# Attention stage of a graph network: VectorE's work ordered by half, ScalarE's exponentials ahead of its copies of source rows

## The edit

VectorE used to do the scans of both halves, then both adds, then both differences; it now does scan, add and difference of half 0 and then those of half 1. ScalarE used to place the source rows of chunk c+1 and then take the exponentials of chunk c; it now takes the exponentials first.

```diff
             for at in steps(act):
                 c, i, k = at(0)
+                exponentials(c, 0)
+                exponentials(c, 1)
                 if at(1):
                     place_sources(*at(1))
-                exponentials(c, 0)
-                exponentials(c, 1)
                 if at(1):
                     take_spread(*at(1), 0)
                     take_spread(*at(1), 1)
@@
                 v.wait_ge(pen_in[k], (i + 1) * DMA)
-                for u in range(2):
-                    v.wait_ge(x_done, 2 * c + u + 1)
-                    st.did(scan(now[u][:, 1:W + 1], pen[:, k], mxv[:, u, 1], was[u], ALU.add, ALU.max))
+                v.wait_ge(x_done, 2 * c + 1)
+                st.did(scan(now[0][:, 1:W + 1], pen[:, k], mxv[:, 0, 1], was[0], ALU.add, ALU.max))
                 st.wait()
                 st.did(tt(mxv[:, 0, 0], now[0][:, 0:W], pen[:, k], ALU.add))
-                tt(mxv[:, 1, 0], now[1][:, 0:W], pen[:, k], ALU.add).then_inc(pen_read, 1)
                 st.wait()
                 tt(arg[:, 0], mxv[:, 0, 0:2], now[0][:, 1:W + 1].rearrange("p (o x) -> p o x", o=1).to_broadcast([P, 2, W]),
                    ALU.subtract).then_inc(args_in, 1)
+                v.wait_ge(x_done, 2 * c + 2)
+                st.did(scan(now[1][:, 1:W + 1], pen[:, k], mxv[:, 1, 1], was[1], ALU.add, ALU.max))
+                st.wait()
+                tt(mxv[:, 1, 0], now[1][:, 0:W], pen[:, k], ALU.add).then_inc(pen_read, 1)
                 v.wait_ge(pen_read, c + 1)
                 tt(arg[:, 1], mxv[:, 1, 0:2], now[1][:, 1:W + 1].rearrange("p (o x) -> p o x", o=1).to_broadcast([P, 2, W]),
                    ALU.subtract).then_inc(args_in, 1)
```

## The computation

```python
h_src = feat[src][:, :, None]
w_m = (efeat @ W_msg + b_msg).reshape(E, in_f, -1)
w_a = (efeat @ W_attn + b_attn).reshape(E, in_f, -1)
e1, e2 = w_m * h_src, w_a * h_src
seg_max = segment_max(e2, dst)
ex = exp(e2 - seg_max[dst])
denom = segment_sum(ex, dst)
ft = segment_sum(e1 * ex / denom[dst], dst)
return ft.sum(axis=1)
```

## The kernel as it stood

| | before |
|---|---|
| median of 3 runs | 6147.85 us (6147.02 to 6151.58) |
| profiled execution, its own time | 6147.27 us |
| profiled execution, span | 6145.5 us |
| busy over the span: GpSimd (POOL), VectorE (DVE), TensorE (PE), ScalarE (ACT) | 72%, 64%, 47%, 23% |
| between 1200 and 1400 us: POOL, DVE, PE, ACT busy | 157.05, 183.79, 148.34, 85.20 us |
| attention, mean of one: multiplication, running maximum, add of half 0, difference of half 0 | 1219, 1268, 691, 1218 ns |
| attention, mean of one: denominator scan, numerator scan, ratio, part product | 1275, 1256, 682, 682 ns |
| attention, mean of one POOL gather of targets, gather of sources, scatter | 1150, 1160, 1059 ns |

### One profiled run, no edit

One profiled execution on the slowest core, in us unless ns is written; L12 is line 12 of the kernel. 1 busy time (PEld: TensorE's weight loads), 2 busy tenths in 40 slices (PEclk: granted clock), 3 DMA queues, 4 the chain that ended last, 5 costly groups with the idle time before them and its releaser, 6 DMA issues. The chain is left out here.

```text
span 6145.5 us, 56550 instructions
## 1 busy us (share of the span) xinstructions
PE 2895.6 (47%) x11892; PEld 1751.6 (29%) x11892; DVE 3960.9 (64%) x7151; ACT 1407.9 (23%) x3210; POOL 4454.5 (72%) x4040
## 2 busy tenths in 40 slices
PE   0777777777761010101037770001322344449998
PEld 0444444444430010101025550000111222224444
DVE  7999998999887555555547765553444222348886
ACT  1444444444430000000000000000111111125555
POOL 0777777777777888888867757776777577678883
PEclk9999999999999999999999999999999999999999
DMA  5222222222222222222210002222222222255552
GB/s 218 70 54 54 54 54 54 54 54 54 54 45 56 36 28 36 28 36 28 28 10 16 17 19 28 31 31 32 36 30 35 29 36 36 35 138 146 165 148 86
DMA packets 443729, 337.73 MB, mean 55 GB/s; under 512 B 291023, under 2 KB 397760, under 8 KB 443038
## 3 DMA queue, kind: packets, MB, share of 16 engines
q0 software_dynamic: 178432, 81.58, 13.1%
q1 hardware_dynamic: 211192, 232.33, 12.0%
q10 hardware_dynamic: 54054, 23.29, 1.3%
HBM read 190.56 MB, written 152.56 MB: 56 GB/s over the span
## 5 line engine op out<-in xcount | busy, mean ns | idle before, releaser
L614 PE MATMUL p_w<-att_ef,att_w 17*128 17x512 f32 x784 | 704.2, 1075 | 199.7 <-DMA att_ef<-in_ef_t 123.4
L830 POOL DMA_INDIRECT l_nodes<-ms_total,ms_to x392 | 615.9, 1571 | 133.2 <-issue 121.5
L561 POOL DMA_INDIRECT att_xsr<-x_and_h,att_xsi x392 | 450.1, 1148 | 265.9 <-DMA att_xsi<-in_src_s 147.0
L861 PE MATMUL p_ms<-one_only,ms_same_before 128*128 128x49 bf16 x392 | 85.5, 218 | 1072.3 <-DVE ms_same_before L950 1072.3
L570 POOL DMA_INDIRECT att_xdr<-in_x,att_xdi x392 | 448.3, 1144 | 119.5 <-issue 118.9
L1257 POOL DMA_INDIRECT g_rows<-t3a_rows,g_idx x392 | 400.2, 1021 | 173.2 <-issue 121.0
L579 POOL DMA_INDIRECT att_nodes<-att_rows,att_end x392 | 420.2, 1072 | 131.6 <-issue 120.1
L1615 POOL DMA_INDIRECT final_nodes<-fs_rows,end_f x392 | 419.8, 1071 | 119.5 <-issue 119.5
L1257 POOL DMA_INDIRECT g_rows<-t3b_rows,g_idx x392 | 402.2, 1026 | 135.8 <-issue 125.4
L815 POOL DMA_INDIRECT ms_a<-att_nodes,ms_idx x392 | 400.3, 1021 | 138.2 <-issue 104.5
L1257 POOL DMA_INDIRECT gf_rows<-t_rows,gf_idx x392 | 390.2, 995 | 133.7 <-issue 124.7
(11 more groups left out here) (336 smaller groups left out, 7973.3 us busy)
## 6 DMA issues: line engine op xcount, KB each, us to landing
final_nodes<-att_zeros SPq DMA_DIRECT2D x98, 512.0 KB, 2.7
ng_f<-final_nodes SPq DMA_DIRECT2D x56, 896.0 KB, 5.9
ms_srow<-in_src_rows SPq DMA_DIRECT2D x28, 896.0 KB
x_and_h<-ft_row ACTq DMA_DIRECT2D x14, 896.0 KB, 3.6
att_pen<-pen_row SPq DMA_DIRECT2D x98, 128.0 KB, 3.3
t3c_rows<-g_row SPq DMA_DIRECT2D x28, 448.0 KB
fs_rows<-t3c_rows POOLq DMA_DIRECT2D x28, 448.0 KB
ft_x<-in_x SPq DMA_DIRECT2D x14, 448.0 KB
```

The source lines that it names most:

```text
L561: nc.gpsimd.indirect_dma_start(out=xs_rows[:, k, t, :], out_offset=None, in_=d["xh"][:, :], in_offset=bass.IndirectOffsetOnAxis(ap=xs_idx[ ...
L614: mm = nc.tensor.matmul(p_w[u][:, q, :], weights[:, (2 * q + u) * P:(2 * q + u + 1) * P], ef[:, k, :], start=True, stop=True)
L830: nc.gpsimd.indirect_dma_start(out=d["a1"][:, :], out_offset=bass.IndirectOffsetOnAxis(ap=to_idx[:, g, t:t + 1], axis=0), in_=total[:, g, ...
```

## Forecast, written ahead of the run

GpSimd's indirect DMAs were taken to bound attention at 17.0 us a chunk. Two thirds of 78 us for delays behind VectorE instructions, +52 us, gave 6,200 us, range 6,125 to 6,245.

## On the chip

New time over old: 1.0052, so slower.

The changed kernel takes 6180.94 us (median of 5 runs, 6178.65 to 6184.04), the kernel before 6148.44 us in the same comparison: a ratio of 1.0052, 95% interval 1.0039 to 1.0064, so it is slower. The profiled execution has a span of 6176.9 us against 6145.5 us.

The account below looks back on a forecast made before the run.

Parts of the forecast that it names:

- GpSimd sets the pace: Attention stage: GpSimd's twelve indirect DMAs a chunk, one every 1.42 us, make a chunk 17.0 us, 98 chunks about 1,669 us.
- VectorE's saved wait for exponentials: VectorE in attention: most of its 96 us wait goes, about 1.1 us per chunk, which by itself brings nothing.
- The multiplication will follow the source copy by about 3 us instead of 8.5: Attention chunk: VectorE's multiplication starts about 3 us behind ScalarE's source copy instead of 8.5 estimate.
- Four of GpSimd's requests are held: Under scan 0, difference 0, add 1 and a ratio or part product: 2.7 us, a chunk of 17.8 us.
- Two thirds of 78 us: Attention's 98 chunks: likeliest case, two thirds of the way from no change to 78 us more, +52 us.
- the bad phase: Attention: VectorE's shifted work meets four GpSimd requests, 0.8 us more a chunk, 78 us over 98 chunks.
- The chained order: VectorE in attention: unhidden dependencies cost some 0.3 us per chunk, which its slack absorbs.
- The strongest way to the other side: Attention: few collisions, a chunk at VectorE's own 16.3 us, kernel near 6,080 us; faster by over 0.2% given 0.18.

## Review

### Why the prediction was right, and where its size was off

Main cause of the outcome: GpSimd's indirect DMAs, twelve for each chunk of 512 edges, set the pace of attention, and they are held while VectorE runs an instruction with two SBUF inputs. The change gave VectorE another phase against them, so that they are held longer: 13.88 us of GpSimd busy time a chunk after 13.47 us, a chunk of 17.54 us after 17.12 us, 32.5 us in all. With scans, adds and differences reading one operand from PSUM in the changed kernel, at the same lengths, the chunk fell to 16.34 us and the kernel to 6086.27 us; the few GpSimd instructions still held, one a chunk, all lay under ratios and part products, which kept two SBUF inputs. With 0.4 us of useless work ahead of the first scan it fell to 6124.68 us. Neither fits a kernel that is bound by VectorE's work or by its DMA queues.

The Trainium skill, page "SBUF — State Buffer", section "Who interferes with whom", states that a VectorE instruction with two SBUF inputs contends with a GpSimd instruction that reads SBUF. By that rule the instructions under multiplications and under the denominator and numerator scans, which have an operand in PSUM, should be free, and the others held to the end of VectorE's instruction. The traces agree: 0.99 us under the multiplication and 1.97 us under the difference in the kernel before, and in the chunk shown of the changed kernel ends 0.77 to 0.86 us behind the holder. The same section tells of a probe in which `tensor_tensor` did not stall a DMA from GpSimd; for the indirect DMAs here it does, by 1.03 us under the difference (1.97 us after 0.94 us undisturbed), and the measurement decides.

Point by point:

- GpSimd sets the pace, VectorE's saved wait for exponentials is worth nothing by itself: right. The wait for exponentials (75.2 us between 400 and 1600 us before) disappeared, and 96.0 us of waiting for the spread rows took its place.
- The multiplication will follow the source copy by about 3 us instead of 8.5: right, 3.2 us. This comes from ScalarE's half of the change, the exponentials ahead of the source copies: alone it gave 17.56 us a chunk and 6181.53 us. VectorE's half alone, the work ordered by half, gave 17.31 us and 6167.44 us. The kernel before took 6158.15 us beside these two.
- Four of GpSimd's requests are held, by 0.9, 0.7, 0.6 and 0.5 us, 2.7 us a chunk against the 1.9 us of before: the mechanism was right, and this is the term that was mis-sized. The usual chunk has three held, under scan and difference of half 0 and the difference of half 1, in the chunk shown by 0.85, 0.78 and 0.62 us, 2.25 us in all. The source gather expected to be held by the add of half 1 started at 1231.57, within 0.1 us of the gap between scan and add, and passed in 0.99 us. Part products did hold requests, but only in 11 of 68 chunks, two of them each time (1.48 and 1.40 us long). The mean is about 2.4 us a chunk (17.54 us less the 15.1 us of twelve undisturbed ones), so the chunk grew by 0.42 us and not by 0.8, and between 200 and 400 us not at all.
- Two thirds of 78 us, 52 us, was forecast; 32.5 us came. The share of two thirds was a judgement between no change and the bad phase, with no working behind it; that the measured time lies inside the range owes something to it.
- The chained order (scan, add, difference of one half, each needing the one ahead) costs VectorE 0.3 us a chunk, absorbed by its slack: right as to VectorE's own time. It measured 0.39 us, and in the changed kernel VectorE has 1.4 us of idle time a chunk. With VectorE as the pace it shows in full: with the PSUM operands the chained kernel took 37 us more than the unchained one. But the order is not free of effect otherwise: without ScalarE's half it cost 9.3 us, with 1.27 us of VectorE's time idle in each chunk, an effect that the prediction put at nothing.
- The strongest way to the other side, a phase with few collisions and 16.3 us a chunk, was not what the change led to. A phase in which VectorE is the pace does exist: the changed kernel with 0.4 us of extra VectorE work ran at 16.78 us a chunk, with VectorE never waiting for the spread rows. But two or three requests a chunk were held there too, and 16.3 us was reached only with the PSUM operands.

What stays open: why the changed kernel settles where VectorE waits for the gathers and not where GpSimd is drawn along by VectorE. Both exist, and 0.4 us of shift chose between them; the settling itself was not followed. Why VectorE's order alone costs 9.3 us over the kernel before was not taken apart. In its trace the chunk is 0.19 us longer, but the two traces were taken at different times, and the kernel before took 6148.44 us beside the one and 6158.15 us beside the other.

### What to carry to other kernels

Where GpSimd issues indirect DMAs all the time and an instruction of it is sometimes 1.0 and sometimes 2.0 us long, lay its long instructions beside VectorE's: if they end a fixed time after VectorE's (0.74 to 0.90 us in all eight kernels here), the two are coupled, and a reordering on VectorE or ScalarE must be judged by which requests it puts under which instruction. An operand in PSUM takes a VectorE instruction out of the coupling at no cost in length (the difference took 1220 ns with it and 1225 ns without). A wait taken off an engine that isn't the pace comes back elsewhere, and what it moves on the way can cost more than nothing.

### What the hardware showed that was not expected

More VectorE work made the kernel faster: 0.4 us a chunk added, 0.76 us a chunk gone (17.54 to 16.78 us). And two engines can run at one period without a semaphore between them showing a wait: with one or two extra instructions GpSimd's gaps stay at 0.3 us, yet its chunk follows VectorE's, 16.78 us with one and 17.18 us with two.
